# GpSimd forms the GRU's reset state in the exact sweeps, the candidate stays in PSUM, and its tanh moves one step nearer the gates

## The chip, the cores and the metric

One Trainium2 chip, 8 cores, one launch. The time is that of the slowest core, in microseconds of device time. All cores run the same program: each computes both recurrences for one of the two sequences in full, and the attention and expert rows of its own quarter of 128 tokens. There is no traffic between cores.

## What is computed

The reference takes x (2 sequences, 512 tokens, 128 features) and a condition vector per sequence. Cut to what matters:

```python
x = x + attention(lstm(x, h0=cond), ...)      # band of 32, then a layer norm
x = x + experts(gru(cond, x), ...)            # top 2 of 8 experts
# the GRU, one token after the other:
z = sigmoid(xzt + h @ U_z + vz)
r = sigmoid(xrt + h @ U_r + vr)
hh = tanh(xht + (r * h) @ U + vh)
h = (1.0 - z) * h + z * hh
```

The names below: r and z are the gates, keep is 1 - z, "cand" is hh, r * h is the reset state ("rh"), z * hh is the candidate's share ("new").

## The kernel before

The recurrences are not run token by token but in sweeps over the whole sequence. A sweep takes the states of the last sweep as known, computes gates and candidate for all tokens from them with matrix products, and then runs h = keep * h + new along the tokens as one scan on VectorE. After enough sweeps the states no longer change; 13 sweeps for the LSTM, 15 for the GRU (numbered 0 to 14). The first 8 GRU sweeps (0 to 7) are "rough", in f16 tiles whose names end in 16; sweeps 8 to 14 are "exact", in f32. Features lie on the 128 partitions and tokens on the free axis.

A sweep has 4 chunks of 128 tokens (NCH = 4). A step s is one chunk of one sweep: sweep k = s // 4, chunk j = s % 4, 60 steps in the GRU, of which steps 32 to 59 are exact. Every engine has its own loop over the steps, written out by hand, and all order between engines is by semaphores that count steps.

The pre-activations stay in PSUM from sweep to sweep, and TensorE only adds what the change of the state brings. Chunk j has the r part in bank j, and z part, candidate part and a "guess" (the old state, for the difference) in bank 4 + j, in columns 0, 2 and 3 of four blocks of 128. The block 1 of that bank is free in the GRU.

- TensorE (`gru`, from line 1259), iteration s: the gate products of step s, once the state change g_d of step s - 4 is there (line 1290). Then the candidate of step s - 1: it waits for keep of that step (`kept`, line 1306; keep reads the bank that is written), takes back the old product (`u_neg` times the old g_rh, line 1310; in sweep 8 an f16 product, line 1308), waits for the new g_rh (line 1311) and adds `gu` times it (line 1315), which releases the tanh (g_cand_pre). All products are recorded at line 1030. Last, in some steps, a product for the experts (`units_early`).
- ScalarE (`gru`, from line 516), iteration s: tanh of step s - 2 (line 522), r of step s (534), z (536), keep (537), and in steps 36 to 51 a copy of a weight (`w_guard`, line 575).
- VectorE (`gru`, from line 838), iteration s: g_rh of step s (`reset_state`, 846), the scan of step s - 2 (`new_state`, 867), g_new of step s - 1 (`candidate_share`, 855), in the exact sweeps the state change g_d of step s - 2 (`state_change`, 877), and in sweep 13 also g_all_d (882).
- GpSimd has no part in the sweeps. It makes constants, `u_neg` (443), `x_lnb` (446) and four small powers (452).

The order on VectorE also guards the scan: the scan of step s writes the first state that g_rh of step s + 1 reads, and g_rh of step s + 2 stands ahead of the scan.

The kernel's second half (experts) starts when the last scans are done; a path at the end, not taken with this data, repeats the sweeps.

Of the kernel before, what the change touches and what calls it, by code (L numbers as in the profile page):

```python
# [33 lines left out]
ALU = mybir.AluOpType  # L34
# [28 lines left out]
def recurrent_kernel(nc: bass.Bass, t_in, out: bass.AP):  # L63
    with ExitStack() as ctx:
        def sb(name, shape, dt=F32):
            return ctx.enter_context(nc.sbuf_tensor(name, shape, dt))
# [88 lines left out]
        g_cand = sb("g_cand", [128, NCH, CH])  # L155
        g_new = sb("g_new", [128, NCH, CH])
# [44 lines left out]
        def g_guess(j):  # L201
            return ps[:, G_BANK + j, 3 * CH:4 * CH]

# [78 lines left out]
        g_rh_ready, g_cand_pre, g_cand_ready = sweep_sem("g_rh_ready"), sweep_sem("g_cand_pre"), sweep_sem("g_cand_ready")  # L282
        g_new_ready, g_h_ready, g_d_ready = sweep_sem("g_new_ready"), sweep_sem("g_h_ready"), sweep_sem("g_d_ready")
# [19 lines left out]
        def kept(eng, s):  # L303
            eng.wait_ge(g_keep_ready, s + 1)

# [99 lines left out]
        def _(pool):  # L405
# [50 lines left out]

            def stages():
                barrier(pool, 1)
                full_sweeps(pool, lambda k, n: None, L_PEELED, lambda side: barrier(pool, side))
                barrier(pool, 0)  # L460
                inv_deviation()
                barrier(pool, 1)
                full_sweeps(pool, lambda k, n: None, G_PEELED, lambda side: barrier(pool, side))
# [4 lines left out]
        def _(act):  # L468
# [47 lines left out]
            def gru(k0, n, rough=0, beside={}):  # L516
                for s in range(n + 2):
                    if 0 <= s - 2 < n and k0 + (s - 2) // NCH:
                        k, i = k0 + (s - 2) // NCH, (s - 2) % NCH
                        cand = g_cand16 if k < rough else g_cand  # L520
                        act.wait_ge(g_cand_pre, nth(s - 2, k0, 1))
                        act.activation(cand[:, i, :], g_pre(i, 2), ACT.Tanh).then_inc(g_cand_ready, 1)  # L522
                    if s < n and k0 + s // NCH == 0:

                        rz, keep, cand = (g_rz16, g_keep16, g_cand16) if rough else (g_rz, g_keep, g_cand)
                        act.wait_ge(g_z_pre, s + 1)
                        act.activation(rz[:, s, 1, :], g_pre(s, 1), ACT.Sigmoid).then_inc(g_z_ready, 1)
                        act.activation(keep[:, s, :], g_pre(s, 1), ACT.Sigmoid, scale=-1.0).then_inc(g_keep_ready, 1)
                        act.activation(cand[:, s, :], g_pre(s, 2), ACT.Tanh).then_inc(g_cand_ready, 1)
                    elif s < n:  # L530
                        k, j = k0 + s // NCH, s % NCH
                        rz, keep = (g_rz16, g_keep16) if k < rough else (g_rz, g_keep)
                        act.wait_ge(g_r_pre, nth(s, k0, 1))
                        act.activation(rz[:, j, 0, :], g_pre(j, 0), ACT.Sigmoid).then_inc(g_r_ready, 1)  # L534
                        act.wait_ge(g_z_pre, s + 1)
                        act.activation(rz[:, j, 1, :], g_pre(j, 1), ACT.Sigmoid).then_inc(g_z_ready, 1)  # L536
                        act.activation(keep[:, j, :], g_pre(j, 1), ACT.Sigmoid, scale=-1.0).then_inc(g_keep_ready, 1)  # L537
                    if s in beside:
                        beside[s]()
# [72 lines left out]
        def _(dve):  # L612
# [225 lines left out]
            def gru(k0, n, rough=0, own_at=None, beside={}):  # L838

                def reset_state(s):  # L840

                    k, j = k0 + s // NCH, s % NCH
                    rz, states = (g_rz16 if k < rough else g_rz), (g_rough[(k - 1) % 3] if k <= rough else g_h)
                    rh = (g_rh16 if k < rough else g_rh)[k % 2]
                    dve.wait_ge(g_r_ready, nth(s, k0, 1))
                    dve.tensor_tensor(rh[:, j, :], rz[:, j, 0, :], states[:, j * CH:(j + 1) * CH],  # L846
                                      ALU.mult).then_inc(g_rh_ready, 1)

                def candidate_share(s):

                    k, j = k0 + s // NCH, s % NCH
                    rz, cand, new = (g_rz16, g_cand16, g_new16) if k < rough else (g_rz, g_cand, g_new)
                    dve.wait_ge(g_z_ready, s + 1)
                    dve.wait_ge(g_cand_ready, s + 1)
                    dve.tensor_tensor(new[:, j, :], rz[:, j, 1, :], cand[:, j, :], ALU.mult).then_inc(g_new_ready, 1)  # L855

                def new_state(s):

                    k, j = k0 + s // NCH, s % NCH
                    keep, new, h = (g_keep16, g_new16, g_rough[k % 3]) if k < rough else (g_keep, g_new, g_h)  # L860
                    kept(dve, s)
                    dve.wait_ge(g_new_ready, s + 1)
# [4 lines left out]
                    dve.tensor_tensor_scan(h[:, j * CH + 1:(j + 1) * CH + 1], keep[:, j, :], new[:, j, :],  # L867
# [18 lines left out]
                for s in range(n + 2):  # L886
                    if s < n and k0 + s // NCH:
                        reset_state(s)
# [139 lines left out]
        def _(pe):  # L1028
# [230 lines left out]
            def gru(k0, n, rough=0, early=NCH):  # L1259
                for s in range(n + 1):  # L1260
# [41 lines left out]
                    if s:  # L1302
                        k, j = k0 + (s - 1) // NCH, (s - 1) % NCH
                        if k:
# [6 lines left out]
                            pe.wait_ge(g_rh_ready, nth(s - 1, k0, 1))  # L1311
# [151 lines left out]
```

## Time and profile before

| | us |
|---|---|
| median of 3 runs | 129.47 |
| lowest and highest | 127.91, 129.89 |
| the profiled execution | 129.25 |
| its span on the slowest core (core 7) | 127.5 |
| spans of the 8 cores | 125.9 to 127.5 |

The span is the time from the first to the last instruction of one core. Rows of the profile give, for each group or instruction, the engine (PE is TensorE, PEld its weight loads, DVE VectorE, ACT ScalarE, POOL GpSimd), the line, and output and input tiles. All times are microseconds from the start of the span unless marked ns. Instructions on one engine overlap: the next one often starts before the last one's end, so what an instruction costs its engine is the distance from start to start. Ends of matrix products are modelled, and spans on GpSimd are rough.

### The profile page before, as it was taken

How to read it: one execution, taken by the hardware profiler on the slowest of the kernel's cores; microseconds unless marked ns; L12 is line 12 of the kernel's file. 1: busy time of each engine (PE TensorE's matmuls, PEld its weight loads, DVE VectorE, ACT ScalarE, POOL GpSimd, SP SyncE). 2: the span in 40 equal slices, each digit the busy share in tenths (PEclk: the TensorE clock that was granted, in tenths of full speed). 3: DMA queues.
4: the chain of work that ended last, by engine and by line, in shares of the span. 5: the costliest groups of instructions: out<-in, count | busy, mean ns of one | idle time of the engine just before them, and what ended most of it. 6: DMA issues, size and time to landing. Idle time of an engine off the chain costs nothing.

```text
span 127.5 us, 3609 instructions; the slowest of 8 cores (125.9 to 127.5 us)
## 1 busy us (share of the span) xinstructions
PE 111.7 (88%) x1121; PEld 84.6 (66%) x1121; DVE 114.8 (90%) x481; ACT 101.3 (79%) x435; POOL 8.6 (7%) x35
## 2 busy tenths in 40 slices
PE   5789999998787887999978888888999999999990
PEld 1279899798333433789656454446877799988980
DVE  2597999999999999998449999999999999999872
ACT  4258999988889889686367999999999999884720
POOL 7500200000000000004330000000000000000000
PEclk9999999999999999999999999999999999999999
DMA  2527233234220000000000000000000000000001
GB/s 49 152 77 241 85 87 85 82 87 99 77 78 1 0 0 5 3 0 5 0 3 0 0 0 8 0 0 3 5 0 3 0 0 5 0 3 0 8 0 36
DMA packets 4104, 4.10 MB, mean 32 GB/s; under 512 B 232, under 2 KB 3696, under 8 KB 4080
## 3 DMA queue, kind: packets, MB, share of 16 engines
q1 hardware_dynamic: 3936, 3.74, 10.2%
q8 instruction: 10, 0.16, 0.5%
q10 hardware_dynamic: 144, 0.08, 0.4%
q14 instruction: 14, 0.11, 0.4%
HBM read 3.76 MB, written 0.07 MB: 30 GB/s over the span
## 4 chain that ended last, share of the span: by engine, by line
PE 34%; DVE 34%; ACT 14%; issue 11%; DMA 4%; DVEq 1%; SPq 0%
PE ps L1030 33%; DVE g_new L855 5%; DVE g_rough L867 4%; DVE l_d L670 4%; DMA wx_x<-in_wx_x 4%; DVE l_c L685 4%; DVE l_ig L663 3%; ACT l_ifo L486 3%; DVE l_h L658 3%; DVE g_rh L846 2%; ACT g_rz L534 2%; ACT l_tc L484 2%; ACT g_cand L522 2%; ACT g_rz L536 2%; ACT g_rz L537 2%
## 5 line engine op out<-in xcount | busy, mean ns | idle before, releaser
L486 ACT ACTIVATE l_ifo<-ps 128x384 f32<-128x384 f32 (+1 forms) x52 | 24.9, 480 | 0.0
L479 ACT ACTIVATE l_g<-ps 128x128 f32<-128x128 f32 (+1 forms) x52 | 14.4, 276 | 7.3 <-PE ps L1030 4.9
L685 DVE TENSOR_TENSOR_SCAN l_c<-l_ifo,l_c,l_ig 128x128 f32<-128x128 f32 (+1 forms) x39 | 18.5, 475 | 0.2
L1030 PE MATMUL ps<-warm_rhs 128*128 128x384 bf16 (+1 forms) x59 | 16.5, 377 | 1.5 <-POOL warm_rhs L408 1.5
L522 ACT ACTIVATE g_cand<-ps 128x128 f16<-128x128 f32 (+1 forms) x56 | 16.6, 296 | 0.7 <-PE ps L1030 0.5
L534 ACT ACTIVATE g_rz<-ps 128x128 f16<-128x128 f32 (+1 forms) x56 | 15.8, 282 | 1.5 <-PE ps L1030 1.1
L484 ACT ACTIVATE l_tc<-l_c 128x128 f32<-128x128 f32 (+1 forms) x52 | 15.8, 304 | 0.5 <-DVE l_c L685 0.2
L536 ACT ACTIVATE g_rz<-ps 128x128 f16<-128x128 f32 (+1 forms) x56 | 15.6, 278 | 0.0
L855 DVE TENSOR_TENSOR g_new<-g_rz,g_cand 128x128 f16<-128x128 f16 (+1 forms) x60 | 14.3, 238 | 0.1
L1030 PEld LDWEIGHTS ps<-l_d,wh_lead 128*128 128x128 f16 x96 | 5.4, 97 | 13.1 <-DVE l_d L670 13.1
L1030 PE MATMUL ps<-g_rough,gu_lead 128*128 128x128 f16 x64 | 11.1, 223 | 3.0 <-DVE g_rough L867 0.4
L663 DVE TENSOR_TENSOR l_ig<-l_ifo,l_g 128x128 f32<-128x128 f32 (+1 forms) x52 | 13.1, 251 | 0.6 <-ACT l_ifo L486 0.5
L1030 PE MATMUL ps<-l_d,wh_lead 128*128 128x128 bf16 x96 | 9.5, 222 | 4.3 <-DVE l_d L670 3.6
L867 DVE TENSOR_TENSOR_SCAN g_rough<-g_rz,g_rough,g_new 128x128 f16<-128x128 f16 x24 | 11.7, 488 | 0.0
L1030 PE MATMUL ps<-g_rh,rest 128*128 128x128 f32 x56 | 11.0, 279 | 0.0
L1030 PE MATMUL ps<-l_rough,wh_lead 128*128 128x128 f16 x96 | 10.8, 221 | 0.1
L1030 PE MATMUL ps<-g_rh,u_neg 128*128 128x128 f32 x48 | 10.6, 303 | 0.0
L1030 PEld LDWEIGHTS ps<-g_rough,gu_lead 128*128 128x128 f16 x64 | 5.4, 97 | 7.6 <-DVE g_rough L867 7.0
L867 DVE TENSOR_TENSOR_SCAN g_h<-g_keep,g_h,g_new 128x128 f32<-128x128 f32 x21 | 10.1, 482 | 0.1
L1030 PE MATMUL ps<-g_rough,gu_neg 128*128 128x128 f16 x56 | 9.7, 219 | 0.0
L1030 PE MATMUL ps<-g_d,gu_lead 128*128 128x128 bf16 x48 | 8.6, 224 | 0.9 <-DVE g_d L877 0.2
L1030 PEld LDWEIGHTS ps<-g_rh,rest 128*128 128x128 f32 x56 | 8.5, 192 | 0.0
(189 smaller groups left out, 308.9 us busy)
## 6 DMA issues: line engine op xcount, KB each, us to landing
w<-in_W SPq DMA_DIRECT2D x8, 256.0 KB
rest<-in_rest SPq DMA_DIRECT2D x1, 768.0 KB, 5.4
wx_x<-in_wx_x SPq DMA_DIRECT2D x1, 320.0 KB, 4.0
wh<-in_Wh SPq DMA_DIRECT2D x1, 256.0 KB, 2.8
wx_x<-in_wx_x SPq DMA_DIRECT2D x1, 192.0 KB, 5.1
small<-in_small ACTq DMA_DIRECT2D x1, 80.0 KB, 3.7
out<-sums SPq DMA_DIRECT2D x1, 64.0 KB, 2.0
b<-in_b SPq DMA_DIRECT2D x1, 4.0 KB
```

The costliest lines, as they stand in the source:

```text
L479: act.activation(cell[:, j, :], l_pre(j, 3), ACT.Tanh).then_inc(l_g_ready, 1)
L484: act.activation(tc[:, i, :], l_c[:, i * CH:(i + 1) * CH], ACT.Tanh).then_inc(l_tc_ready, 1)
L486: act.activation(ifo[:, j, :, :].rearrange("p g t -> p (g t)"), l_pre(j, 0, 3), ACT.Sigmoid).then_inc(l_ifo_ready, 1)
L522: act.activation(cand[:, i, :], g_pre(i, 2), ACT.Tanh).then_inc(g_cand_ready, 1)
L534: act.activation(rz[:, j, 0, :], g_pre(j, 0), ACT.Sigmoid).then_inc(g_r_ready, 1)
L536: act.activation(rz[:, j, 1, :], g_pre(j, 1), ACT.Sigmoid).then_inc(g_z_ready, 1)
L663: dve.tensor_tensor(ig[:, j, :], ifo[:, j, 0, :], cell[:, j, :], ALU.mult).then_inc(l_ig_ready, 1)
L670: dve.tensor_tensor(change, state, l_guess(i), ALU.subtract).then_inc(l_d_ready, 1)
L685: dve.tensor_tensor_scan(l_c[:, j * CH:(j + 1) * CH], ifo[:, j, 1, :], ig[:, j, :], l_c[:, j * CH - 1:j * CH] if j else 0.0, ALU.mult, ALU ...
L855: dve.tensor_tensor(new[:, j, :], rz[:, j, 1, :], cand[:, j, :], ALU.mult).then_inc(g_new_ready, 1)
L867: dve.tensor_tensor_scan(h[:, j * CH + 1:(j + 1) * CH + 1], keep[:, j, :], new[:, j, :], h[:, j * CH:j * CH + 1] if j else 0.0, ALU.mult, ...
L1030: return pe.matmul(out_, lhsT, rhs, start=start, stop=True, skip_group_check=True)
```

## The change

In the exact sweeps:

- the product r * h moves from VectorE to GpSimd, which waits for r and increments a new semaphore, g_exact_rh_ready. TensorE waits for that one before the candidate's product, and VectorE's scan of step s waits for the product of step s + 1. In the rough sweeps the product stays on VectorE.
- cand and new are no tiles in SBUF any more: tanh writes the free block of bank 4 + j (`g_share`), `candidate_share` multiplies in place there, and the scan reads it.
- ScalarE's order in iteration s is r(s), z(s), tanh(s - 1), keep(s). In the rough sweeps it stays tanh(s - 2), r(s), z(s), keep(s).

The arithmetic is the same. The diff, cut to its core:

```diff
+        def g_share(j):
+
+            return ps[:, G_BANK + j, CH:2 * CH]
...
+        def reset_done(eng, s, k0, rough):
+
+            if k0 + s // NCH < max(1, rough):
+                eng.wait_ge(g_rh_ready, nth(s, k0, 1))
+            else:
+                eng.wait_ge(g_exact_rh_ready, nth(s, k0, max(1, rough)))
...
+            def gru(k0, n, rough=0):
+                for s in range(n):
+                    k, j = k0 + s // NCH, s % NCH
+                    if k >= max(1, rough):
+                        states = g_rough[(k - 1) % 3] if rough and k == rough else g_h
+                        pool.wait_ge(g_r_ready, nth(s, k0, 1))
+                        pool.tensor_tensor(g_rh[k % 2][:, j, :], g_rz[:, j, 0, :], states[:, j * CH:(j + 1) * CH],
+                                           ALU.mult).then_inc(g_exact_rh_ready, 1)
+
+            gru(0, GRU_SWEEPS * NCH, GRU_ROUGH)
...
             def gru(k0, n, rough=0, beside={}):
-                for s in range(n + 2):
-                    if 0 <= s - 2 < n and k0 + (s - 2) // NCH:
-                        k, i = k0 + (s - 2) // NCH, (s - 2) % NCH
-                        cand = g_cand16 if k < rough else g_cand
-                        act.wait_ge(g_cand_pre, nth(s - 2, k0, 1))
-                        act.activation(cand[:, i, :], g_pre(i, 2), ACT.Tanh).then_inc(g_cand_ready, 1)
+                def candidate(s):
+                    k, i = k0 + s // NCH, s % NCH
+                    cand = g_cand16[:, i, :] if k < rough else g_share(i)
+                    act.wait_ge(g_cand_pre, nth(s, k0, 1))
+                    act.activation(cand, g_pre(i, 2), ACT.Tanh).then_inc(g_cand_ready, 1)
+
+                for s in range(n + 1):
+                    if s > 1 and 0 < k0 + (s - 2) // NCH < rough:
+                        candidate(s - 2)
                     if s < n and k0 + s // NCH == 0:
 
-                        rz, keep, cand = (g_rz16, g_keep16, g_cand16) if rough else (g_rz, g_keep, g_cand)
+                        rz, keep, cand = (g_rz16, g_keep16, g_cand16[:, s, :]) if rough else (g_rz, g_keep, g_share(s))
                         act.wait_ge(g_z_pre, s + 1)
                         act.activation(rz[:, s, 1, :], g_pre(s, 1), ACT.Sigmoid).then_inc(g_z_ready, 1)
                         act.activation(keep[:, s, :], g_pre(s, 1), ACT.Sigmoid, scale=-1.0).then_inc(g_keep_ready, 1)
-                        act.activation(cand[:, s, :], g_pre(s, 2), ACT.Tanh).then_inc(g_cand_ready, 1)
+                        act.activation(cand, g_pre(s, 2), ACT.Tanh).then_inc(g_cand_ready, 1)
                     elif s < n:
                         k, j = k0 + s // NCH, s % NCH
                         rz, keep = (g_rz16, g_keep16) if k < rough else (g_rz, g_keep)
@@ -534,7 +558,11 @@
                         act.activation(rz[:, j, 0, :], g_pre(j, 0), ACT.Sigmoid).then_inc(g_r_ready, 1)
                         act.wait_ge(g_z_pre, s + 1)
                         act.activation(rz[:, j, 1, :], g_pre(j, 1), ACT.Sigmoid).then_inc(g_z_ready, 1)
+                        if s and k0 + (s - 1) // NCH >= max(1, rough):
+                            candidate(s - 1)
                         act.activation(keep[:, j, :], g_pre(j, 1), ACT.Sigmoid, scale=-1.0).then_inc(g_keep_ready, 1)
+                    elif k0 + (s - 1) // NCH:
+                        candidate(s - 1)
...
                 def reset_state(s):
 
                     k, j = k0 + s // NCH, s % NCH
-                    rz, states = (g_rz16 if k < rough else g_rz), (g_rough[(k - 1) % 3] if k <= rough else g_h)
-                    rh = (g_rh16 if k < rough else g_rh)[k % 2]
                     dve.wait_ge(g_r_ready, nth(s, k0, 1))
-                    dve.tensor_tensor(rh[:, j, :], rz[:, j, 0, :], states[:, j * CH:(j + 1) * CH],
-                                      ALU.mult).then_inc(g_rh_ready, 1)
+                    dve.tensor_tensor(g_rh16[k % 2][:, j, :], g_rz16[:, j, 0, :],
+                                      g_rough[(k - 1) % 3][:, j * CH:(j + 1) * CH], ALU.mult).then_inc(g_rh_ready, 1)
 
                 def candidate_share(s):
 
                     k, j = k0 + s // NCH, s % NCH
-                    rz, cand, new = (g_rz16, g_cand16, g_new16) if k < rough else (g_rz, g_cand, g_new)
+                    if k < rough:
+                        rz, cand, new = g_rz16, g_cand16[:, j, :], g_new16[:, j, :]
+                    else:
+                        rz, cand, new = g_rz, g_share(j), g_share(j)
                     dve.wait_ge(g_z_ready, s + 1)
                     dve.wait_ge(g_cand_ready, s + 1)
-                    dve.tensor_tensor(new[:, j, :], rz[:, j, 1, :], cand[:, j, :], ALU.mult).then_inc(g_new_ready, 1)
+                    dve.tensor_tensor(new, rz[:, j, 1, :], cand, ALU.mult).then_inc(g_new_ready, 1)
 
                 def new_state(s):
 
                     k, j = k0 + s // NCH, s % NCH
-                    keep, new, h = (g_keep16, g_new16, g_rough[k % 3]) if k < rough else (g_keep, g_new, g_h)
+                    if k < rough:
+                        keep, new, h = g_keep16, g_new16[:, j, :], g_rough[k % 3]
+                    else:
+                        keep, new, h = g_keep, g_share(j), g_h
                     kept(dve, s)
+                    if k and s + 1 < n and k0 + (s + 1) // NCH > rough:
+                        reset_done(dve, s + 1, k0, rough)
                     dve.wait_ge(g_new_ready, s + 1)
                     if j:
                         wait(dve, g_h_ready, s)
                     if rough and s == (BASE_SWEEP + 1) * NCH:
                         dve.wait_ge(base_ready, 1)
-                    dve.tensor_tensor_scan(h[:, j * CH + 1:(j + 1) * CH + 1], keep[:, j, :], new[:, j, :],
+                    dve.tensor_tensor_scan(h[:, j * CH + 1:(j + 1) * CH + 1], keep[:, j, :], new,
                                            h[:, j * CH:j * CH + 1] if j else 0.0, ALU.mult, ALU.add).then_inc(g_h_ready, 1)
...
                 for s in range(n + 2):
-                    if s < n and k0 + s // NCH:
+                    if s < n and 0 < k0 + s // NCH < rough:
                         reset_state(s)
...
-                            pe.wait_ge(g_rh_ready, nth(s - 1, k0, 1))
+                            reset_done(pe, s - 1, k0, rough)
```

## Rows read from the trace of the kernel before

**Rows 1.** The page of the profile, busy time and share of the span by engine.
```profile
PE 111.7 (88%) x1121; PEld 84.6 (66%) x1121; DVE 114.8 (90%) x481; ACT 101.3 (79%) x435; POOL 8.6 (7%) x35
```

**Rows 2.** Table by stretches: window and length, busy us by engine, granted clock, DMA.
```profile
92.53:110.38 17.85, 17.12 (x158) 14.85 (x159) 17.85 (x75) 17.54 (x90) 0.00 (x0) 1.00 0.00 1
```

**Rows 3.** Timeline of one exact step: start us, duration us, engine, line, operation.
```profile
92.21 0.28 DVE L877 TENSOR_TENSOR g_d<-g_h,ps 128x128 bf16<-128x128 f32 x1
...
92.41 0.29 DVE L846 TENSOR_TENSOR g_rh<-g_rz,g_h 128x128 f32<-128x128 f32 x1
...
92.53 0.29 ACT L522 ACTIVATE g_cand<-ps 128x128 f32<-128x128 f32 x1
...
92.55 0.10 PEld L1030 LDWEIGHTS ps<-g_d,gu_lead 128*128 128x128 f16 x1 [0.28 <-DVE g_d L877]
...
92.61 0.48 DVE L867 TENSOR_TENSOR_SCAN g_h<-g_keep,g_h,g_new 128x128 f32<-128x128 f32 x1
...
92.82 0.28 ACT L534 ACTIVATE g_rz<-ps 128x128 f32<-128x128 f32 x1
...
92.99 0.27 ACT L536 ACTIVATE g_rz<-ps 128x128 f32<-128x128 f32 x1
...
93.00 0.27 DVE L855 TENSOR_TENSOR g_new<-g_rz,g_cand 128x128 f32<-128x128 f32 x1
...
93.15 0.28 ACT L537 ACTIVATE g_keep<-ps 128x128 f32<-128x128 f32 x1
...
93.31 0.32 ACT L575 ACTIVATE w_guard<-w 128x128 bf16<-128x128 f32 x1
...
93.51 0.29 ACT L522 ACTIVATE g_cand<-ps 128x128 f32<-128x128 f32 x1
```

**Rows 4.** Timeline of the first exact steps, ScalarE and TensorE's weight loads.
```profile
88.42 0.28 ACT L534 ACTIVATE g_rz<-ps 128x128 f32<-128x128 f32 x1
...
88.87 0.27 ACT L537 ACTIVATE g_keep<-ps 128x128 f32<-128x128 f32 x1
...
89.19 0.30 ACT L534 ACTIVATE g_rz<-ps 128x128 f32<-128x128 f32 x1
...
89.74 0.28 ACT L522 ACTIVATE g_cand<-ps 128x128 f32<-128x128 f32 x1
...
90.05 0.10 PEld L1030 LDWEIGHTS ps<-g_rh,gu_neg 128*128 128x128 f16 x1
...
90.11 0.30 PEld L1030 LDWEIGHTS ps<-g_rh,rest 128*128 128x128 f32 x2
```

**Rows 5.** Timeline of the last exact step.
```profile
115.58 0.27 ACT L537 ACTIVATE g_keep<-ps 128x128 f32<-128x128 f32 x1
...
115.64 0.29 DVE L846 TENSOR_TENSOR g_rh<-g_rz,g_h 128x128 f32<-128x128 f32 x1
...
115.91 0.30 PEld L1030 LDWEIGHTS ps<-g_rh,u_neg 128*128 128x128 f32 x2 [0.23 <-ACT g_keep L537]
...
116.12 0.30 PEld L1030 LDWEIGHTS ps<-g_rh,rest 128*128 128x128 f32 x2
...
116.66 0.28 ACT L522 ACTIVATE g_cand<-ps 128x128 f32<-128x128 f32 x1 [0.47 <-PE ps L1030]
...
117.09 0.27 DVE L855 TENSOR_TENSOR g_new<-g_rz,g_cand 128x128 f32<-128x128 f32 x1
...
117.45 0.48 DVE L867 TENSOR_TENSOR_SCAN g_h<-g_keep,g_h,g_new 128x128 f32<-128x128 f32 x1
```

**Rows 6.** Timeline of GpSimd, whole span.
```profile
1.50 0.29 POOL L410 TENSOR_SCALAR_AFFINE_SELECT ident<-ident 128x128 f32<-128x128 f32 x1
...
13.07 0.70 POOL L443 TENSOR_SCALAR u_neg<-rest 128x128 f32<-128x128 f32 x1 [6.82 <-DMA rest<-in_rest]
...
57.32 1.57 POOL L446 TENSOR_SCALAR x_lnb<-wx_x,small 128x512 f32<-128x512 f32 x1 [43.55 <-DVE l_c L685]
...
61.05 0.57 POOL L452 TENSOR_TENSOR rstd<-var_eps,neg_half 128x1 f32<-128x1 f32 x1 [2.16 <-DVE var_eps L801]
```

More of the change, by code:

```diff
@@ L154, in recurrent_kernel @@
         g_rh = [sb(f"g_rh{p}", [128, NCH, CH]) for p in range(2)]
-        g_cand = sb("g_cand", [128, NCH, CH])
-        g_new = sb("g_new", [128, NCH, CH])
         qkv_chunks = sb("qkv_chunks", [128, NCH, 3, CH])
@@ L282, in recurrent_kernel @@
         g_rh_ready, g_cand_pre, g_cand_ready = sweep_sem("g_rh_ready"), sweep_sem("g_cand_pre"), sweep_sem("g_cand_ready")
+        g_exact_rh_ready = sweep_sem("g_exact_rh_ready")
         g_new_ready, g_h_ready, g_d_ready = sweep_sem("g_new_ready"), sweep_sem("g_h_ready"), sweep_sem("g_d_ready")
@@ L462, in stages @@
                 barrier(pool, 1)
-                full_sweeps(pool, lambda k, n: None, G_PEELED, lambda side: barrier(pool, side))
+                full_sweeps(pool, gru, G_PEELED, lambda side: barrier(pool, side))
             general_path(pool, stages)
```

## Prediction

> **What bounds the kernel now.** I read the page first, then the exact GRU sweeps in the table by stretches, then one step of them in the timeline, and last the places where the order of the engines is disturbed: the first and the last exact step. A step here is one chunk of 128 tokens in one sweep, numbered s; sweep 8 begins at s = 32 and the last step is 59, so the change touches 28 steps.
>
> The page gives VectorE the largest share of the span, 90%; GpSimd is busy 8.6 us in all [rows 1]. In the stretch of 17.85 us that covers most exact steps VectorE is busy for all 17.85 us, at a granted clock of 1.00 [rows 2]. The timeline of one step shows why [rows 3]: VectorE starts the state change g_d at 92.21, the reset product g_rh at 92.41, the scan at 92.61, the candidate's share g_new at 93.00, and the next tanh follows the last one after 93.51 - 92.53 = 0.98 us. So start to start g_d costs 0.20, g_rh 0.20, the scan 0.39, and g_new the rest, 0.19: 0.98 us a step. The product's own duration is 0.29 us, but the next instruction starts 0.20 us after it, and 0.20 is what its removal frees. TensorE waits 0.28 us per step for g_d. ScalarE runs a tanh (92.53), r (92.82), z (92.99), keep (93.15) and a weight copy (93.31), the copy only in 16 of the steps.
>
> Over all exact steps: the tanh of step 32 starts at 89.74 [rows 4] and that of step 59 at 116.66 [rows 5]: 26.92 us in 27 steps, 1.00 us each (the last sweep has one more VectorE instruction a step).
>
> **What the change removes.** VectorE loses g_rh in 28 steps. If it stayed the bound, a step would take 0.98 - 0.20 = 0.78 us, and the kernel would gain 27 x 0.20 = 5.4 us. That is the gain on offer; whether it is had depends on what is late next.
>
> **The product on GpSimd.** No exact product on GpSimd is in the trace. The nearest rows [rows 6]: a one-input product of the same 128x128 f32 size took 0.70 us, the same kind on 512 columns 1.57, so 2.3 ns a column above some 0.41; a two-input power of one column took 0.57; a plain select over 128x128 took 0.29. Below, 0.29; above, the two-input one plus 127 columns at 2.3 ns, 0.86 us. I take 0.70, the row of the same size and arithmetic. At 0.98 us a step GpSimd could keep up with any of these. It waits with nothing else in its queue, so nothing is held up behind it.
>
> The GPSIMD Engine Reference of the Trainium skill (Performance versus the Vector engine) gives 4497 ns for a two-input add over 2048 columns, an estimate of 0.28 us for 128 columns plus dispatch; with the 0.41 us above it is again about 0.7, and the sum would not move.
>
> **The product's new waiters.** TensorE waits for it before the candidate's product, and VectorE's scan of step s waits for the product of step s+1, whose first column it overwrites. Both are priced below, against the step that results.
>
> **In place in PSUM.** The tanh writes, and g_new reads and writes, PSUM instead of SBUF. g_d already reads PSUM, at the spacing of 0.20 that g_rh has from SBUF [rows 3]. I cost these edits at 0 (bounds -0.02 to +0.05 us per instruction, about the spread of those spacings); the idle time VectorE gets hides a loss.
>
> **The moved tanh.** This is the step that decides. Follow the semaphores:
> 1. TensorE's candidate work of step s first waits for keep(s), line 1306, since it writes the bank that keep reads. Then come u_neg times the old product and gu times the new one, and tanh(s) may start.
> 2. Before, ScalarE's order is tanh(s-2), r(s), z(s), keep(s). After, it is r(s), z(s), tanh(s-1), keep(s).
> 3. So after the change keep(s) stands behind tanh(s-1), and tanh(s) waits for TensorE's work that waits for keep(s). That is a loop of one step: keep(s), TensorE, tanh(s), keep(s+1). Before, the same loop went round in two steps.
>
> Its length can be read in the trace, because in the last exact step nothing else hides it [rows 5]: keep(59) starts at 115.58 and lasts 0.27; the weights of u_neg start at 115.91, and the view names keep as the releaser; those of gu start 0.21 later at 116.12 (the product g_rh had ended at 115.93, so it isn't what they waited for); the tanh starts at 116.66. From keep to tanh: 1.08 us. To it comes the issue of keep behind the tanh. ScalarE starts the instruction behind one of its activations 0.16 to 0.17 us later (r to z 0.17, z to keep 0.16) [rows 3]; I take 0.17. The loop is 1.25 us a step. The same loop before: 1.08 + 0.17 x 3 to get round r, z and keep = 1.59 us for two steps, 0.80 each, under the 0.98 of VectorE, and so unseen.
>
> **What lies beside it.** At 1.25 us a step, let keep(s-1) start at 0. The weight copy follows at 0.16, r(s) at 0.36 (or 0.16 without the copy). r takes 0.28, two handovers 0.06 each, GpSimd 0.70: the product is there at 1.46. keep(s) starts at 1.25 and the gu weights are due 0.54 later, at 1.79. Slack 0.33 us: GpSimd may take 1.03 us with a copy in the step, 1.23 without. VectorE needs 0.78 and has 0.47 over. g_d(s) is out in time: g_new(s+1) starts some 1.25 + 0.38 after tanh(s), g_d(s) 0.19 later and ends after 0.29, 2.1 us after tanh(s); the gate products of s+4 are due only before TensorE's wait for keep(s+3), at 3 us. So none of them adds to 1.25.
>
> **The sum.** In the first exact steps [rows 4] r(32) at 88.42 lets GpSimd start at 88.76 and end at 89.46; tanh(32) starts 0.06 + 0.54 later, at 90.06 instead of 89.74. Steps 33 to 35 are in sweep 8, where the correction is an f16 product that takes 0.06 us instead of 0.21 (90.05 to 90.11): 1.10 us each, tanh(35) at 93.36. tanh(36) is at 93.36 + 0.17 + 1.08 = 94.61. Then 23 steps of 1.25 = 28.75: tanh(59) at 123.36. Before 116.66: +6.70 us. Behind it: before, the last scan starts 0.79 after that tanh (117.45), because VectorE is still busy with older steps; after, 0.28 + 0.10 + 0.36 = 0.74. That gives 0.05 back. Sum +6.65 us, on the profiled execution's 129.25 us (span 127.5): 135.9. The median of the runs shown is 0.2 higher at 129.47, so 136.0, 5% over it. Each 0.01 us of the loop is worth 0.24 us.
>
> **Rivals.**
> *GpSimd, a port or the clock makes it later still* (0.08; 138.5 to 146). If the product took 1.25 us, the two-step loop r, GpSimd, gu, tanh, keep, copy is 1.25 + 1.48 = 2.73, 1.36 a step in the 16 steps with a copy: +1.8, 138. If the added idle time of TensorE let its granted clock fall from 2.4 GHz to 1.2, the two products' shares of the loop (0.21 each) would double: 0.42 x 24 = 10, 146. Against it: 0.70 has 0.33 of slack, and the clock was 1.00 in that stretch though TensorE waited for g_d in it.
> A port shared by VectorE and GpSimd would strike where VectorE reads two SBUF tiles. After the change only the scans of sweep 7 that run beside sweep 8 and the four g_all_d of sweep 13 do so; each blocked for 0.70 less 0.3 to 0.47 of slack, 7 x 0.4 = 2.8 us at most: 139. The page SBUF — State Buffer of the Trainium skill (Who interferes with whom) says that a VectorE instruction with two SBUF inputs and a GpSimd one that reads SBUF lock each other out whole. No row here shows it.
>
> *The keep loop doesn't bind, GpSimd's does* (0.08; 129 to 132). Without the one-step loop, the two-step one is r 0.28, handovers 0.12, product 0.70, gu to tanh 0.54, to keep 0.17, on to r 0.16, with the copy 0.20 more: 1.97 or 2.17, 0.99 or 1.09 a step. 16 x 0.11 = 1.7 up, about 0.8 down in the last sweep: 130, within 2%.
>
> *Faster* (0.06; 124 to 127). VectorE stays the bound at 0.78: 129.25 - 5.4 = 123.9 at best, or 125 where ScalarE's five instructions (0.86 us in a step with a copy) hold 16 of the steps. For this keep to tanh must take 0.61 us, and GpSimd 0.29. The point from which the change pays at all is 0.81 from keep to tanh; the trace has 1.08. It would take that most of the 0.54 from gu's weights to the tanh, or the 0.33 from keep to TensorE, be an effect of the last step alone. Both are made of a duration (0.27 for keep, 0.30 for two weight loads) and small handovers, so I give it little.
>
> **How the numbers follow.** The likeliest case has 0.78. The loop between 1.17 and 1.35 us gives 134 to 138.4. The range 133.3 to 138.8 takes in the lower of the late cases and leaves out about 2 in 10. About 2% is what a measurement of this kernel tells from no change: slower by more 0.86, within 0.08, faster 0.06.
>
> **What would show it.** Tanh to tanh 1.25 us in the exact steps (before 0.98); keep 0.17 behind the tanh; TensorE's wait for keep, 0.2 us once before, in nearly all exact steps and several us in total; ScalarE waiting for TensorE ahead of the tanh; VectorE idle by some 0.45 us a step and its share of the span falling from 90% to about 81; GpSimd 28 products of about 0.7 us that end before u_neg's successor needs them. Wrong if the steps take 1 us or less, or if the waits ahead of gu name GpSimd.

## The result, and the profile after

| | us |
|---|---|
| median after, 4 runs | 135.73 (135.31 to 136.41) |
| median before, 4 runs | 128.91 (127.91 to 129.89) |
| ratio | 1.057, 95% interval 1.052 to 1.062 |
| the profiled execution | 136.41 |
| its span, slowest core (core 4) | 134.7 |
| spans of the other seven cores | 132.2 to 133.0 (before 125.9 to 126.6) |

The kernel is 5.7% slower. The page of the changed kernel, against [rows 1]: VectorE's share of the span falls from 90% to 85% and no engine takes its place; GpSimd has 28 products more; the group under it is 24 of them (column two: busy us and mean ns).

```profile
PE 113.0 (84%) x1121; PEld 85.3 (63%) x1121; DVE 113.9 (85%) x453; ACT 101.1 (75%) x435; POOL 21.7 (16%) x63
...
L473 POOL TENSOR_TENSOR g_rh<-g_rz,g_h 128x128 f32<-128x128 f32 x24 | 11.1, 461 | 18.7 <-ACT g_rz L558 18.7
```

The waits of the changed kernel in the exact sweeps (who waited for what: us in total, times, the longest). Before, TensorE's wait for keep was there once, 0.23 us [rows 5]:

```profile
PEld ps L1064 <- ACT g_keep L563: 8.7, 21, 0.7
ACT ps L542 <- PE ps L1064: 8.1, 27, 0.8
DVE ps L884 <- ACT ps L542: 6.0, 22, 0.4
PE ps L1064 <- ACT g_keep L563: 3.6, 11, 0.5
```

They make a ring: TensorE waits for keep, ScalarE's tanh (its output is now `ps`) waits for TensorE, VectorE's share waits for the tanh. One step of the changed kernel in the timeline, in the columns of [rows 3]:

```profile
95.71 0.26 ACT L542 ACTIVATE ps<-ps 128x128 f32<-128x128 f32 x1 [0.27 <-PE ps L1064]
95.88 0.27 ACT L563 ACTIVATE g_keep<-ps 128x128 f32<-128x128 f32 x1
...
96.07 0.30 DVE L884 TENSOR_TENSOR ps<-g_rz,ps 128x128 f32<-128x128 f32 x1 [0.40 <-ACT ps L542]
96.20 0.30 PEld L1064 LDWEIGHTS ps<-g_rh,u_neg 128*128 128x128 f32 x2 [0.48 <-ACT g_keep L563]
...
96.24 0.28 ACT L558 ACTIVATE g_rz<-ps 128x128 f32<-128x128 f32 x1
...
96.42 0.30 PEld L1064 LDWEIGHTS ps<-g_rh,rest 128*128 128x128 f32 x2
...
96.58 0.48 DVE L901 TENSOR_TENSOR_SCAN g_h<-g_keep,g_h,ps 128x128 f32<-128x128 f32 x1
96.59 0.46 POOL L473 TENSOR_TENSOR g_rh<-g_rz,g_h 128x128 f32<-128x128 f32 x1 [0.79 <-ACT g_rz L558]
...
96.95 0.26 ACT L542 ACTIVATE ps<-ps 128x128 f32<-128x128 f32 x1 [0.27 <-PE ps L1064]
```

Read it round. The tanh starts at 95.71 and keep 0.17 behind it, at 95.88. It ends at 96.15, and the weights of `u_neg` start at 96.20; those of `gu` at 96.42, 0.22 later; the next tanh at 96.95. From keep to tanh 1.07 us, from tanh to tanh 1.24. The product beside it starts at 96.59 and ends at 97.05: it belongs to the next step, whose `gu` weights start at 97.67, so it lies ready 0.6 us early. VectorE starts its three instructions at 96.07, 96.28 and 96.58 and is then idle until the next tanh is done.

The stretch of 16 of these steps, tanh 35 to tanh 51, in the table by stretches (window and length, then PE, PEld, DVE, ACT and POOL busy, granted clock, DMA). It answers to [rows 2], where VectorE was busy all the time; here for 15.34 of 19.94 us. 19.94 / 16 = 1.246 us a step, at a clock of 1.00:

```profile
93.22:113.16 19.94, 16.18 (x137) 13.21 (x135) 15.34 (x50) 15.63 (x80) 7.30 (x17) 1.00 0.01 1
```

The ends of the exact part on ScalarE: r of step 32, the tanhs of steps 32, 35 and 59:

```profile
88.72 0.28 ACT L558 ACTIVATE g_rz<-ps 128x128 f32<-128x128 f32 x1
...
90.08 0.26 ACT L542 ACTIVATE ps<-ps 128x128 f32<-128x128 f32 x1
...
93.22 0.26 ACT L542 ACTIVATE ps<-ps 128x128 f32<-128x128 f32 x1 [0.26 <-PE ps L1064]
...
123.18 0.26 ACT L542 ACTIVATE ps<-ps 128x128 f32<-128x128 f32 x1 [0.80 <-PE ps L1064]
```

From r(32) to tanh(59) the changed kernel takes 123.18 - 88.72 = 34.46 us; before it was 116.66 - 88.42 = 28.24 [rows 4, 5]. That is +6.22 us, and it accounts for the 6.3 us by which the other seven cores are longer. On all eight cores this stretch takes 28.24 to 28.26 us before and 34.45 to 34.55 after.

### The profile page after: what moved, and what is told of

It reads as the page before. It is cut to its first block, busy times and chain, and to the rows that moved or that the text cites. A ratio compares the mean times of both kernels' runs of the same rounds, so it can differ in the third digit from the quotient of the medians.

```text
span 134.7 us, 3628 instructions; the slowest of 8 cores (132.2 to 134.7 us)
## 1 busy us (share of the span) xinstructions
PE 113.0 (84%) x1121; PEld 85.3 (63%) x1121; DVE 113.9 (85%) x453; ACT 101.1 (75%) x435; POOL 21.7 (16%) x63
## 4 chain that ended last, share of the span: by engine, by line
PE 37%; DVE 26%; ACT 20%; issue 10%; DMA 4%; SPq 0%; DVEq 0%
PE ps L1064 36%; ACT ps L542 4%; DMA wx_x<-in_wx_x 4%; DVE l_d L698 4%; DVE g_rough L901 4%; DVE l_c L713 4%; ACT g_keep L563 3%; DVE l_ig L691 3%; ACT l_ifo L507 3%; DVE l_h L686 3%; DVE g_new L884 2%; ACT l_tc L505 2%; ACT g_rz L558 2%; ACT g_rz L560 2%; ACT g_rz L563 2%
## 5 line engine op out<-in xcount | busy, mean ns | idle before, releaser
L1064 PE MATMUL ps<-warm_rhs 128*128 128x384 bf16 (+1 forms) x59 | 15.9, 365 | 1.5 <-POOL warm_rhs L418 1.5
L1064 PE MATMUL ps<-g_rh,u_neg 128*128 128x128 f32 x48 | 11.7, 325 | 4.7 <-ACT g_keep L563 3.3
L473 POOL TENSOR_TENSOR g_rh<-g_rz,g_h 128x128 f32<-128x128 f32 x24 | 11.1, 461 | 18.7 <-ACT g_rz L558 18.7
L542 ACT ACTIVATE ps<-ps 128x128 f32<-128x128 f32 x28 | 7.3, 262 | 8.3 <-PE ps L1064 8.1
L884 DVE TENSOR_TENSOR ps<-g_rz,ps 128x128 f32<-128x128 f32 x28 | 8.2, 294 | 6.1 <-ACT ps L542 6.0
L1064 PEld LDWEIGHTS ps<-g_rh,u_neg 128*128 128x128 f32 x48 | 7.1, 188 | 8.4 <-ACT g_keep L563 8.2
L901 DVE TENSOR_TENSOR_SCAN g_h<-g_keep,g_h,ps 128x128 f32<-128x128 f32 x21 | 10.1, 479 | 0.4 <-issue 0.2
```

The costliest lines, as they stand in the source:

```text
L473: pool.tensor_tensor(g_rh[k % 2][:, j, :], g_rz[:, j, 0, :], states[:, j * CH:(j + 1) * CH], ALU.mult).then_inc(g_exact_rh_ready, 1)
L542: act.activation(cand, g_pre(i, 2), ACT.Tanh).then_inc(g_cand_ready, 1)
L884: dve.tensor_tensor(new, rz[:, j, 1, :], cand, ALU.mult).then_inc(g_new_ready, 1)
L1064: return pe.matmul(out_, lhsT, rhs, start=start, stop=True, skip_group_check=True)
```

## The experiments

All ratios are to the kernel before on the same chip. "Exact part" is the distance from tanh 32 to tanh 59 in the run's own trace: 26.92 us before, 33.10 in the changed kernel.

**1. The tanh's place alone.** The kernel before with one edit on ScalarE, in the exact sweeps:

```diff
-  tanh(s - 2); r(s); z(s); keep(s)
+  r(s); z(s); tanh(s - 1); keep(s)
```

> The kernel before with one part of the change alone: ScalarE's order in the exact sweeps is r(s), z(s), tanh(s-1), keep(s). The product stays on VectorE, candidate and share stay in SBUF. Theory (the loop keep, TensorE, tanh, next keep is what costs): 1.25 us from tanh to tanh as in the whole change, so 135 to 136 us, ratio to before 1.045 to 1.06. Rival (the loss comes from the product on GpSimd or from PSUM operands on VectorE, the tanh's place is harmless): VectorE stays the bound at 0.98 us a step, ratio 0.99 to 1.01.

Measured 134.40 us, ratio 1.045 (1.040 to 1.051). The timeline of ScalarE in this kernel, keep, tanh, keep (the weight copy, r and z between them left out):

```profile
100.19 0.27 ACT L542 ACTIVATE g_keep<-ps 128x128 f32<-128x128 f32 x1
...
101.26 0.28 ACT L521 ACTIVATE g_cand<-ps 128x128 f32<-128x128 f32 x1 [0.27 <-PE ps L1037]
101.43 0.27 ACT L542 ACTIVATE g_keep<-ps 128x128 f32<-128x128 f32 x1
```

Keep to tanh 1.07 us, then keep 0.17 behind it. The exact part is 33.06 us against 33.10 in the whole change. In the stretch that the change touches, the product on GpSimd and the operands in PSUM neither cost nor give anything beside it. (By the ratios, 1.057 against 1.045, the whole change is 1.1% slower than this kernel. That is not in this stretch, which takes 33.05 or 33.06 us on all cores here and 33.10 to 33.17 there.)

**2. The whole change with keep ahead of the tanh.**

```diff
   act z(s)
-  if s and k0 + (s - 1) // NCH >= max(1, rough):
-      candidate(s - 1)
   act keep(s)
+  if s and k0 + (s - 1) // NCH >= max(1, rough):
+      candidate(s - 1)
```

> The changed kernel with two lines of ScalarE exchanged: r(s), z(s), keep(s), tanh(s-1). Product on GpSimd and operands in PSUM stay. Theory: keep no longer stands behind the tanh, so the loop goes round in two steps: keep to tanh 1.08, on to r 0.16 (0.36 with a weight copy), z 0.17, keep 0.16 = 1.57 (1.77) for two, 0.79 (0.89) a step; the way of the state change round four steps is 3.3 us, 0.83 a step. So 0.83 to 0.89 a step instead of 1.00 before: 27 steps save 3 to 4 us, 125 to 126.5 us, ratio 0.965 to 0.98. Rival (GpSimd or PSUM cost the time): as slow as the whole change, ratio 1.05.

Measured 127.93 us, ratio 0.996 (0.993 to 0.998). The loss is gone by exchanging two instructions. But the gain expected, 3 to 4 us, is not there: the exact part is 26.41 us, half a microsecond less than before. Its timeline shows VectorE and the first weight load of each step's gate products:

```profile
99.79 0.10 PEld L1064 LDWEIGHTS ps<-g_d,gu_lead 128*128 128x128 f16 x1
...
100.27 0.28 DVE L911 TENSOR_TENSOR g_d<-g_h,ps 128x128 bf16<-128x128 f32 x1
...
100.49 0.42 DVE L901 TENSOR_TENSOR_SCAN g_h<-g_keep,ps 128x128 f32<-128x128 f32 x1
...
100.70 0.10 PEld L1064 LDWEIGHTS ps<-g_d,gu_lead 128*128 128x128 f16 x1
...
101.33 0.28 DVE L911 TENSOR_TENSOR g_d<-g_h,ps 128x128 bf16<-128x128 f32 x1
...
101.64 0.48 DVE L901 TENSOR_TENSOR_SCAN g_h<-g_keep,g_h,ps 128x128 f32<-128x128 f32 x1
101.68 0.10 PEld L1064 LDWEIGHTS ps<-g_d,gu_lead 128*128 128x128 f16 x1
...
102.04 0.30 DVE L884 TENSOR_TENSOR ps<-g_rz,ps 128x128 f32<-128x128 f32 x1
```

VectorE starts the scan at 101.64, 0.31 us behind g_d, and the share 0.40 behind that; the scan of chunk 0 at 100.49 comes 0.22 behind g_d. I had reckoned with 0.20. And TensorE goes round in 0.91 and 0.98 us (99.79, 100.70, 101.68) with no wait named between: in 12 of the steps it also has a product for the experts, and these two are of that kind. ScalarE's five instructions need some 0.86 from start to start (0.17, 0.16, 0.16, 0.20 and 0.17). So three engines stand close under VectorE's old 0.98.

In the steps with an experts' product nothing at all is gained: the ten steps from tanh 44 to tanh 54 take 9.53 us here, 9.59 in the kernel before, and 9.57 in experiment 10, where VectorE is relieved further. What holds them is not shown by an experiment of its own; TensorE has the most work there, 0.89 us a step (see 6), which leaves 0.02 to 0.09 us of each step open. (Four steps of the last two sweeps are slower still, see 11.)

**3. The whole change with the tanh two steps behind, as before.**

```diff
-  r(s); z(s); tanh(s - 1); keep(s)
+  tanh(s - 2); r(s); z(s); keep(s)
```

> The changed kernel with the tanh put back two steps behind: tanh(s-2), r(s), z(s), keep(s), as before. Product on GpSimd and operands in PSUM stay. Theory: no one-step loop; ScalarE's own five instructions take 0.87 us in a step with a copy, the state change's way round four steps 0.83: ratio 0.965 to 0.985. Rival (GpSimd or PSUM cost the time): ratio about 1.05.

Measured 127.97 us, ratio 0.997 (0.994 to 0.999), exact part 26.55. The same as 2: once keep does not stand behind the nearer tanh, it is of no account where the tanh stands. The gain expected was missed as in 2.

**4. The kernel before with r, z, keep, tanh(s - 1),** product on VectorE and all in SBUF.

```diff
-  tanh(s - 2); r(s); z(s); keep(s)
+  r(s); z(s); keep(s); tanh(s - 1)
```

> The kernel before with ScalarE's order r(s), z(s), keep(s), tanh(s-1); product on VectorE, candidate and share in SBUF. It tells what the product's place is worth once the order is sound. Theory: VectorE holds the step at 0.98 us as before, ratio 0.99 to 1.01. Rival (the nearer tanh is itself a gain): ratio below 0.985.

Measured 128.28 us, ratio 0.998 (0.996 to 1.001), exact part 26.86. As the theory has it: VectorE still takes 0.98 us in most steps.

**5. A load in the loop, after the change.** Four bf16 products of zeros behind TensorE's wait for keep:

```diff
   kept(pe, s - 1)
+  if k >= max(1, rough):
+      for _ in range(4):
+          mm(g_pre(j, 2), warm_rhs[:, 0:128], warm_rhs[:, 128:256])
```

> The changed kernel with four bf16 products of zeros behind TensorE's wait for keep, in all 28 exact steps (they add zeros to the candidate's part; 0.055 us each by the spacing of TensorE's bf16 products). Theory: they lie in the one-step loop, so each step grows by 0.22 us: 1.47 a step, +6.2 us on the changed kernel, ratio to before 1.095 to 1.115. Rival (the step is set by GpSimd, by VectorE or by the other loop, in which TensorE has 0.3 us to spare): less than +2 us, ratio below 1.07.

Measured 140.40 us, ratio 1.091 (1.083 to 1.100). That is 5.4 us over the kernel of experiment 7 (134.98 us), which ran on the same chip and whose exact part is as long as the changed kernel's. The exact part is 38.24 us. Two tanhs of ScalarE in a row:

```profile
95.55 0.26 ACT L542 ACTIVATE ps<-ps 128x128 f32<-128x128 f32 x1 [0.46 <-PE ps L1064]
...
96.99 0.26 ACT L542 ACTIVATE ps<-ps 128x128 f32<-128x128 f32 x1 [0.46 <-PE ps L1064]
```

1.44 us a step, 0.19 more than without them. So the zeros cost 0.19 and not 0.22, which puts the ratio just under the range expected, but they lie on the path, as a loop of one step needs it.

**6. The same load before the change:** the same four products, at the same place in the kernel before.

> The same four products of zeros in the kernel before. Theory: there the loop goes round in two steps (0.80 each, 0.91 with the zeros) and TensorE waits 0.28 us a step for g_d, so VectorE's 0.98 still sets the step; only the last sweep, where TensorE has more to do, may grow by 0.1 to 0.2 a step. Ratio 1.00 to 1.012. Rival (products in that place cost their time in either order): +6 us, ratio 1.045 to 1.05.

Measured 131.32 us, ratio 1.027 (1.017 to 1.037), exact part 29.48: half of what the load costs in the loop, and more than the theory's range; the rival's, 1.045 to 1.05, is missed too. TensorE's weight loads in this kernel, over one step that has an experts' product (`h_base`), show where:

```profile
105.28 0.10 PEld L1030 LDWEIGHTS ps<-g_d,gu_lead 128*128 128x128 f16 x1
...
105.50 0.27 PEld L1030 LDWEIGHTS ps<-warm_rhs 128*128 128x128 bf16 x4
105.72 0.30 PEld L1030 LDWEIGHTS ps<-g_rh,u_neg 128*128 128x128 f32 x2
105.94 0.30 PEld L1030 LDWEIGHTS ps<-g_rh,rest 128*128 128x128 f32 x2
106.17 0.30 PEld L1030 LDWEIGHTS ps<-h_base,w 128*128 128x128 f32 x2
106.39 0.10 PEld L1030 LDWEIGHTS ps<-g_d,gu_lead 128*128 128x128 f16 x1
```

From gate products to gate products (105.28 to 106.39) there is no gap: 0.22 for them, 0.22 for the zeros, 0.22 for `u_neg`, 0.23 for `gu`, 0.22 for `h_base` = 1.11 us. Without the zeros TensorE needs 0.89 there. The 0.28 us that it waits for g_d in [rows 3] is spare time only of steps without that product; with it the spare time is 0.98 - 0.89 = 0.09. The ten steps from tanh 44 to tanh 54, which all have it, take 11.15 us instead of 9.59. These are 1.6 of the 2.6 us; the rest lies in the other steps and was not followed up. This also bears on 2: a step shorter than 0.89 was never to be had in 12 of the 28.

**7. Each product formed twice on GpSimd,** in the changed kernel.

```diff
+  pool.tensor_tensor(g_rh_spare[:, j, :], g_rz[:, j, 0, :], states[...], ALU.mult)
   pool.tensor_tensor(g_rh[k % 2][:, j, :], g_rz[:, j, 0, :], states[...], ALU.mult)
```

> The changed kernel with GpSimd forming each exact product twice, first into a tile nobody reads. A product takes 0.43 to 0.46 us in the changed kernel's trace, so TensorE gets it some 0.4 us later. Theory: the slack there is 0.33 + (0.70 - 0.46) = 0.57 us in a step with a weight copy, so nothing moves: ratio to before as the changed kernel's, 1.045 to 1.065. Rival (the product is what the step waits for): +0.4 in each of 28 steps, +11 us, ratio 1.13.

Measured 134.98 us, ratio 1.051 (1.043 to 1.058), exact part 33.12: from step to step the second product costs nothing. It costs once, ahead of the exact part: tanh 32 starts 1.87 us behind r(32) instead of 1.36, and TensorE waits 0.46 us for GpSimd there. GpSimd, and the weights of `u_neg` and `gu` in this kernel:

```profile
101.75 0.45 POOL L474 TENSOR_TENSOR g_rh_spare<-g_rz,g_h 128x128 f32<-128x128 f32 x1 [0.38 <-ACT g_rz L560]
...
102.16 0.45 POOL L475 TENSOR_TENSOR g_rh<-g_rz,g_h 128x128 f32<-128x128 f32 x1
...
102.61 0.30 PEld L1066 LDWEIGHTS ps<-g_rh,u_neg 128*128 128x128 f32 x2 [0.48 <-ACT g_keep L565]
...
102.83 0.30 PEld L1066 LDWEIGHTS ps<-g_rh,rest 128*128 128x128 f32 x2
```

The second product starts at 102.16 and ends at 102.61, and `gu` starts at 102.83. GpSimd had 0.6 us to spare and in this step still has 0.2.

**8. Keep first, with candidate and share in SBUF,** product on GpSimd. The edit gives back the tiles g_cand and g_new.

```diff
-  cand = g_cand16[:, i, :] if k < rough else g_share(i)
+  cand = g_cand16[:, i, :] if k < rough else g_cand[:, i, :]
...
-  rz, cand, new = g_rz, g_share(j), g_share(j)
+  rz, cand, new = g_rz, g_cand[:, j, :], g_new[:, j, :]
...
-  keep, new, h = g_keep, g_share(j), g_h
+  keep, new, h = g_keep, g_new[:, j, :], g_h
```

> The keep-first kernel (changed kernel, keep ahead of the tanh) with candidate and share in SBUF tiles again, product on GpSimd. It tells what the operands in PSUM are for. In the changed kernel's trace g_all_d, which reads two SBUF tiles, takes 0.53 to 0.58 us instead of 0.29 where it meets a product. Theory (two SBUF inputs on VectorE and a GpSimd instruction that reads SBUF shut each other out): share and scan are now of that kind, each step loses 0.2 to 0.45 us, +5 to +12 us on the keep-first kernel, ratio to before 1.035 to 1.09. Rival (PSUM is not needed): as the keep-first kernel, ratio 0.99 to 1.00.

Measured 127.91 us, ratio 0.994 (0.990 to 0.998), exact part 26.47, the same as with PSUM. So the theory's price is wrong, but not its mechanism. VectorE's groups by form, first of the keep-first kernel of 2 (operands in PSUM):

```profile
L901 DVE TENSOR_TENSOR_SCAN g_h<-g_keep,g_h,ps 128x128 f32<-128x128 f32 x21 | 10.1, 479 | 0.4 <-ACT g_keep L561 0.2
L884 DVE TENSOR_TENSOR ps<-g_rz,ps 128x128 f32<-128x128 f32 x27 | 7.8, 290 | 0.8 <-ACT ps L542 0.4
...
L901 DVE TENSOR_TENSOR_SCAN g_h<-g_keep,ps 128x128 f32<-128x128 f32 x6 | 2.5, 420 | 0.1
```

and of this one (in SBUF):

```profile
L903 DVE TENSOR_TENSOR_SCAN g_h<-g_keep,g_h,g_new 128x128 f32<-128x128 f32 x19 | 10.2, 537 | 0.2
L886 DVE TENSOR_TENSOR g_new<-g_rz,g_cand 128x128 f32<-128x128 f32 x27 | 7.2, 268 | 0.0
...
L903 DVE TENSOR_TENSOR_SCAN g_h<-g_keep,g_new 128x128 f32<-128x128 f32 x7 | 4.2, 604 | 0.2
```

The scans with two SBUF inputs take 537 and 604 ns instead of 479 and 420, 0.06 and 0.18 us more. They are held by the product: the four scans of this kernel that no product runs beside take 0.47 to 0.49 us, those beside one up to 0.67, while with PSUM the scan with a carried state takes 0.47 or 0.48 beside a product or not. It costs nothing in the time. The likely reasons, argued and not tried: TensorE and ScalarE need near 0.9 us a step anyway, and the share is 22 ns faster from SBUF (268 against 290).

**9. Keep formed from z, the order of the change kept.** If the loop is closed by the PSUM bank that keep reads, then a keep that does not read it opens the loop:

```diff
   z(s); tanh(s - 1)
-  act.activation(keep, g_pre(j, 1), ACT.Sigmoid, scale=-1.0)
+  act.activation(keep, rz[:, j, 1, :], ACT.Copy, scale=-1.0, bias=1.0)
...
-  kept(pe, s - 1)
+  pe.wait_ge(g_z_ready, s)
```

> The changed kernel, ScalarE's order r(s), z(s), tanh(s-1), keep(s) as it is, but in the exact sweeps keep is formed as 1 - z from z in SBUF and no longer reads the PSUM bank; so TensorE may wait for z(s) instead of keep(s). Theory (the loop is closed by TensorE's wait for keep, because keep reads the bank of the candidate): z stands ahead of the tanh, the loop goes round in two steps again, about 0.95 us a step as in the keep-first kernel: ratio to before 0.99 to 1.01. Rival (the tanh ahead of keep costs by itself, through ScalarE's order or VectorE's wait for keep): ratio 1.04 to 1.06.

Measured 128.95 us, ratio 1.006 (1.002 to 1.010), exact part 27.31. With the tanh still ahead of keep the loss is gone but for 0.6%. ScalarE's z and keep of one step, and the weights of `u_neg` of the same step:

```profile
101.02 0.27 ACT L560 ACTIVATE g_rz<-ps 128x128 f32<-128x128 f32 x1
...
101.62 0.30 PEld L1069 LDWEIGHTS ps<-g_rh,u_neg 128*128 128x128 f32 x2
101.64 0.30 ACT L567 ACTIVATE g_keep<-g_rz 128x128 f32<-128x128 f32 x1
```

TensorE is at work on the candidate before keep has started. So the loss came from TensorE's wait for keep. The exact part is still 0.9 us longer than with keep first (26.41); where that comes from is open. From the new keep to the next instruction it is 0.19 or 0.20 us instead of 0.16, which explains a part at most.

**10. Fewer waits on VectorE,** in the exact sweeps of the keep-first kernel: z and keep stand ahead of the tanh on ScalarE, and g_d has already waited for the last scan. (The last step keeps its wait for that scan.)

```diff
-  dve.wait_ge(g_z_ready, s + 1)
   dve.wait_ge(g_cand_ready, s + 1)
...
-  kept(dve, s)
   reset_done(dve, s + 1, k0, rough)
   dve.wait_ge(g_new_ready, s + 1)
-  wait(dve, g_h_ready, s)
```

> The keep-first kernel without those semaphore waits of VectorE that another wait already covers (z and keep stand ahead of the tanh on ScalarE, and g_d of the step before has waited for the scan before). In the keep-first kernel the scan with a carried state starts 0.29 us behind g_d, with four waits ahead of it; the scan of chunk 0, with three, 0.22. Theory A (waits cost VectorE's queue time, some 0.07 us for one): spacing 0.20, VectorE's step 0.90 becomes 0.81; ScalarE's 0.87 and TensorE's 0.91 take over, 0.5 to 1 us are gained, ratio to before 0.985 to 0.993. Theory B (the spacing is the data path's): as the keep-first kernel, 0.994 to 0.998.

Measured 126.90 us, ratio 0.988 (0.983 to 0.992), exact part 25.60. Share, g_d, scan:

```profile
91.39 0.27 DVE L885 TENSOR_TENSOR ps<-g_rz,ps 128x128 f32<-128x128 f32 x1
...
91.57 0.28 DVE L913 TENSOR_TENSOR g_d<-g_h,ps 128x128 bf16<-128x128 f32 x1
...
91.77 0.48 DVE L903 TENSOR_TENSOR_SCAN g_h<-g_keep,g_h,ps 128x128 f32<-128x128 f32 x1
```

The scan with a carried state now starts 0.20 us behind g_d (91.57, 91.77), where it had been 0.29 to 0.31 in most steps, 0.31 in the step shown under 2. That is theory A: two of the four waits ahead of the scan had cost VectorE 0.1 us in such a step. Which of the two it was, or both, the run doesn't tell. The ten steps with an experts' product are no shorter (see 2), so the 0.8 us gained come from the others.

**11. And g_all_d on GpSimd.** In the changed kernel the four subtractions g_all_d of sweep 13, which read two SBUF tiles beside products, showed the mutual hold from both sides:

```profile
116.42 0.53 DVE L916 TENSOR_TENSOR g_all_d<-g_h,g_rough 128x128 f16<-128x128 f32 x1
...
117.67 0.28 DVE L916 TENSOR_TENSOR g_all_d<-g_h,g_rough 128x128 f16<-128x128 f32 x1
117.68 0.58 POOL L473 TENSOR_TENSOR g_rh<-g_rz,g_h 128x128 f32<-128x128 f32 x1 [0.88 <-ACT g_rz L558]
```

The first took 0.53 us (0.28 or 0.29 in the kernel before, without a product beside it); the second started 0.01 us ahead of a product and took 0.28, and it was the product that took 0.58 instead of 0.46. The other two took 0.58 and 0.56. The edit moves them behind the product on GpSimd:

```diff
+  if rough and k0 + (s - 2) // NCH == GRU_SWEEPS - 2:
+      i = (s - 2) % NCH
+      pool.wait_ge(g_h_ready, s - 1)
+      pool.tensor_tensor(g_all_d[:, i, :], g_h[...], g_rough[...], ALU.subtract).then_inc(g_all_d_ready, 1)
```

> The kernel of fewer waits with g_all_d of sweep 13 formed by GpSimd behind its product. In the keep-first kernel these four subtractions on VectorE took 0.28 to 0.58 us (0.58 where one met a GpSimd product) and TensorE waited for them 1.1 us; the four steps from the tanh of step 54 to that of step 58 took 4.88 us together. Theory: without them on VectorE these steps fall to about 1.0 each, 0.5 to 1 us gained on the kernel of fewer waits, ratio to before 0.978 to 0.988. Rival (GpSimd gives them too late, behind its product, and TensorE waits as long): no gain.

Measured 126.60 us, ratio 0.985 (0.980 to 0.989), exact part 25.22: 0.4 us less than in 10 by the trace, within the scatter by the ratios. It is the fastest version, 1.5% faster than the kernel before. Its interval is clear of no change, though 1.5% is less than the 2% that the prediction named as the least a measurement tells.

**12. Fewer waits in the kernel before:** the same three waits left out, for z, for keep and for the last scan.

> The kernel before with only the same covered waits of VectorE left out. There its instructions start 0.20, 0.20, 0.39 and 0.19 us apart and fill the step. Theory A (the queue's waits are part of these spacings): below 0.98 us a step, ratio 0.97 to 0.99. Theory B (the spacings are the data path's, the queue runs ahead): ratio 0.997 to 1.003.

Measured 128.00 us, ratio 0.997 (0.994 to 1.001), exact part 26.68. Theory B's range, and not told from no change. The spacings bear it out: the scan mostly starts 0.20 or 0.21 us behind the product in both kernels, with three waits ahead of it or with one. That the queue is ahead of the engine there, with the product between g_d and the scan, is argued, not shown.

## Why the prediction was right

*The loop.* The prediction stood on one reading: keep to tanh 1.08 us in the last exact step, and 0.17 from tanh to keep, 1.25 a step. Measured over 16 steps: 1.246. Experiment 1 has it without anything else of the change; 5 makes it longer by what is put in; 9 opens it at the wait.

*Its start.* The steps of sweep 8 took (93.22 - 90.08) / 3 = 1.05 us where the prediction had 1.10, and tanh 32 came 1.36 us behind r(32) instead of 1.64, because the product took 0.43 us there and not 0.70. These two terms were mis-sized, by 0.15 and 0.28 us. Up to tanh 59 the sum had +6.70 us, and the trace has +6.22. The last scan starts 0.76 us behind that tanh (123.94), where 0.74 was forecast and 0.79 had been, so the +6.65 became +6.19.

*The product.* 0.70 us was read from a one-input product of the same size; it took 0.43 to 0.46. Behind the first exact step it was hidden, as forecast, and experiment 7 shows with how much to spare.

*The sum against the runs.* The median of the runs rose by 6.8 us (135.73 - 128.91), the spans of the seven cores other than the slowest by 6.3. The half microsecond between does not come from the stretch that was changed, which is alike on all cores. It lies ahead of r(32), which starts between 86.5 and 88.7 us depending on the core, and behind tanh 59 (10.8 to 11.5 us to the end), in both kernels; in the profiled executions the slowest core is late by up to 2 us ahead of r(32). That the medians differ for the same reason is argued, not shown. Experiment 1, with nearly the same exact part, rose by 6.05 in medians of 4 and 25 runs.

*PSUM at no cost.* Right: tanh into PSUM 0.26 us instead of 0.29, share 0.29 to 0.30 instead of 0.27, both hidden. 

*The shared port.* The hold that the prediction named as a rival is there: three of the four g_all_d took 0.53 to 0.58 us, and the last two scans of sweep 7, beside the first products, 0.69 and 0.54 instead of 0.48. It was priced at up to 2.8 us and the g_all_d cost 0.05 at most, since the steps from tanh 51 to tanh 59 took (123.18 - 113.16) / 8 = 1.25 us like the others, one of them 1.30. The page SBUF — State Buffer of the Trainium skill (Who interferes with whom) says that an instruction of VectorE with two SBUF inputs and one of GpSimd that reads SBUF shut each other out, and that issue order decides who waits; by that rule, the trace agrees on both points, in the rows of experiment 11. The wait is shorter there than what was left of the other instruction: the product beside the first g_all_d ran from 116.35 to 116.81, 0.39 us beyond its start at 116.42, and g_all_d took 0.24 longer.

*VectorE's idle time.* Forecast 0.45 us a step and a share of 81%; the stretch of 16 steps has (19.94 - 15.34) / 16 = 0.29, and the share is 85%. The start-to-start cost of 0.20 was subtracted from busy time, but once instructions no longer overlap each shows its full duration, 0.27 to 0.48. The time was not touched by it, as VectorE didn't set the step.

*The gain on offer.* 5.4 us was named as what VectorE alone would give, and 123.9 to 127 as the fast rival's time. Here the prediction's reading was too kind: it took TensorE's wait of 0.28 us from a step without an experts' product, and spacings of 0.20 for instructions with other waits ahead of them. With the loop opened, the change gives 0.4 us by the medians and 0.5 by the exact part, and some 1.7 after two more edits (128.25 - 126.60 and 26.92 - 25.22). The steps with an experts' product did not become shorter at all.

## What to carry to other kernels

When an instruction is moved up in one engine's hand-written order, list what is then behind it, and for each of those ask whether the moved instruction waits, through other engines, for it one step earlier. If so, the path once round is a lower bound of the step, and its length can be read before any change where the pipeline runs dry, at the last step. And before work is taken off the busiest engine, add up the other engines' start-to-start spacings in the fullest kind of step, not in a typical one: here they stood at 0.86 and 0.89 us under 0.98.

## What was not expected of the hardware

A two-input f32 product over 128x128 on GpSimd took 0.43 to 0.46 us, less than the one-input product by a constant of the same size (0.70 us [rows 6]). Two of them back to back started 0.41 us apart.

Semaphore waits ahead of a VectorE instruction were not free even where what they waited for was done. From g_d to the scan it was mostly 0.29 to 0.31 us behind four waits, 0.22 or 0.23 behind three (the scan of chunk 0, which has no carried state), and 0.20 behind two, for both kinds of scan. In the kernel before, where the product stands between, the scan followed at 0.20 or 0.21 behind three waits and behind one, and leaving them out changed the time by 0.3%, not told from nothing.
